# An attention and experts kernel: where a pair's side products stand between its rounds

**Profiler page.** How to read it: one execution, slowest core, us unless ns; L and a number is a source line. 1 busy time by engine, 2 the same in 40 slices (tenths; PEclk the granted TensorE clock), 3 DMA queues, 4 the chain that set the end, 5 groups by cost and what they waited for, 6 DMA issues and landing times.

```text
span 691.6 us, 15594 instructions
## 1 busy us (share of the span) xinstructions
PE 597.2 (86%) x4988; PEld 470.3 (68%) x4994; DVE 371.4 (54%) x1039; ACT 296.8 (43%) x702; POOL 154.2 (22%) x171
## 2 busy tenths in 40 slices
PE   3688898888988888898998999999999999997575
PEld 2455665655656566565776777788999999996353
DVE  7647765694757659576656333222323323334386
ACT  1134655464544646455453311244444444443341
POOL 7400002024060411506041620012222222222000
PEclk9898999999999999999999999999999999999699
DMA  9849999001010000101000260036766667773932
GB/s 279 264 124 346 349 349 322 4 1 42 0 41 0 12 29 0 41 0 38 5 20 25 76 236 0 0 127 199 214 205 220 208 210 219 209 216 107 274 116 78
DMA packets 65773, 90.02 MB, mean 130 GB/s; under 512 B 5936, under 2 KB 46864, under 8 KB 65616
## 3 DMA queue, kind: packets, MB, share of 16 engines
q1 hardware_dynamic: 60368, 75.54, 35.8%
q0 software_dynamic: 5376, 14.11, 5.8%
HBM read 51.40 MB, written 38.22 MB: 130 GB/s over the span
## 4 chain that ended last, share of the span: by engine, by line
PE 41%; issue 25%; DVE 12%; POOL 9%; ACT 6%; DMA 3%; SPq 1%; DVEq 1%; POOLq 0%; ACTq 0%
PE ps L583 11%; PE ps L748 9%; POOL eod L573 7%; PE ps L666 3%; PE ps L696 3%; PE ps L624 3%; ACT arena L1017 3%; PE ps L701 3%; ACT arena L1057 2%; DMA arena<-in_patches 2%; DVE arena L1364 2%; POOL xrow L533 2%; PE ps L709 1%; POOL xrow L532 1%; PE ps L675 1%
## 5 line engine op out<-in xcount | busy, mean ns | idle before, releaser
L1017 ACT ACTIVATE arena<-ps 128x164 f32<-128x164 f32 (+4 forms) x320 | 146.7, 500 | 238.7 <-PE ps L666 66.1
L583 PE MATMUL ps<-arena 128*72 128x256 f32 (+5 forms) x264 | 77.0, 451 | 20.8 <-DMA arena<-in_patches 14.6
L942 PE MATMUL ps<-arena 128*128 128x128 f32 x768 | 93.8, 275 | 0.6 <-ACT arena L1017 0.6
L951 PE MATMUL ps<-arena 128*128 x384 | 91.0, 379 | 0.0
L942 PEld LDWEIGHTS ps<-arena 128*128 128x128 f32 x768 | 89.5, 192 | 0.9 <-ACT arena L1017 0.8
L573 POOL DMA_INDIRECT eod<-arena,backi x48 | 46.2, 963 | 188.0 <-DVE arena L1575 188.0
L1199 ACT ACTIVATE arena<-ps,eb1T 128x128 f32<-128x128 f32 x192 | 54.9, 368 | 70.3 <-PE ps L942 70.3
L583 PEld LDWEIGHTS ps<-arena 128*128 128x128 f32 (+1 forms) x264 | 49.2, 193 | 43.2 <-DMA arena<-in_patches 14.7
L748 PE MATMUL ps<-arena 128*128 128x256 f32 x304 | 69.9, 381 | 5.4 <-ACT arena L1017 4.9
L951 PEld LDWEIGHTS ps<-arena 128*128 128x128 f32 x384 | 69.1, 190 | 8.0
L1575 DVE TENSOR_TENSOR arena<-ps,arena 128x256 f32<-128x256 f32 x48 | 20.4, 425 | 99.4 <-PE ps L951 99.4
(11 more groups left out here) (194 smaller groups left out, 876.9 us busy)
## 6 DMA issues: line engine op xcount, KB each, us to landing
arena<-in_ew SPq DMA_DIRECT2D x56, 512.0 KB, 3.7
xg<-blank SPq DMA_DIRECT2D x21, 1088.0 KB, 12.9
arena<-xg SPq DMA_DIRECT2D x48, 136.0 KB, 2.9
arena<-eod SPq DMA_DIRECT2D x8, 512.0 KB
out<-arena SPq DMA_DIRECT2D x16, 128.0 KB
arena<-in_patches SPq DMA_DIRECT2D x1, 1296.0 KB
arena<-eod SPq DMA_DIRECT2D x8, 144.0 KB
arena<-in_eb SPq DMA_DIRECT2D x1, 1024.0 KB, 8.8
```

The source lines that it names most:

```text
L583: last = pe.matmul(o, a, b, start=(n == 0), stop=(n == len(pairs) - 1))
L942: last = pe.matmul(ps[:, 1 + p, m * 128:(m + 1) * 128], w1[p][:, k, m * 128:(m + 1) * 128], tokT[p][:, k, :], start=(k == 0), stop=(k == 1))
L951: last = pe.matmul(ps[:, 4 + p, 0:D], hidT[p][:, k, :], w, start=(k == 0), stop=(k == 3))
L1017: return act.activation(o, i_, ACT.Copy)
```

**Old kernel.**

| | before |
|---|---|
| median of 3 runs | 692.61 us (692.33 to 695.95) |
| the profiled execution's own time, its span | 693.5 us, 691.6 us |
| TensorE busy (matmuls) | 597.2 us, 86% of the span |
| VectorE, ScalarE, GpSimd busy | 371.4, 296.8, 154.2 us |
| TensorE busy from 105 to 330 us, five stretches of 45 us | 37.8 to 39.1 us of each |
| one pair in the middle, its four rounds (243.26 to 284.25 us) | 41 us |
| the squarings, in the chain that ended last | from about 395 to 450 us |

**Computes.**

```python
h = concat([patches(x) @ W, w[x_txt]], axis=1)            # (16, 164, 256)
z = layernorm(h)
c_kv = z @ W_dkv.T;  q = z @ W_dq.T @ W_uq.T               # latents of 128, heads of 16
attn = softmax(causal(q_lat @ c_kv.T / 4))                 # 16 heads, 164 x 164
h = h + heads(attn @ c_kv, v_eff)
xn = layernorm(layernorm(h)) * gamma + beta                # norm before and inside the feed-forward part
abel = gelu(xn @ abel_w + abel_b)
logits = xn @ gate_w + gate_b;  topw, topi = top_k(logits, 2)
moe = sum over the two experts e of softmax(topw) * (gelu(xn @ ew1[e] + eb1[e]) @ ew2[e] + eb2[e])
for i in range(3): moe = moe @ expm(gens[i])               # 256 x 256 rotations
gate = sigmoid(concat([abel, moe]) @ gc_w + gc_b)
out = h + layernorm(h) + abel * (1 - gate) + moe * gate
```

**Change tried.**

- Products of the neighbouring pairs move to a place between a round's scores and the transposes of the round before's probabilities: `turn_x` (round 0), the y transposes of the texts (round 1), the query half of the heads (round 2) and `values`, now the next pair's (round 3); in the last pair two of three `horner` products.
- `turn_xn` and `abel_and_gate` of a pair move from the round 3 of the next pair to the round 0 of the pair behind that one, `pick_experts` to its round 3, and `ranks` and `find_slots` one pair later as well, into the round 0 of the pair after. The copy of xn's transpose moves from ScalarE to VectorE.
- ScalarE takes `probs` directly behind the copies of y, ahead of the copies of latents and keys; VectorE takes the next pair's first norm in round 3.
- The text probabilities of both samples are transposed ahead of the patches'. Four bodies instead of two stand outside the loop over pairs. Horner's third step moves into the last pair; the gate and routing of pair 6 stand behind the loop, and the last two horner steps come ahead of the last pair's gate.

```diff
         def pair_loop(eng, body):
-            body(0, 0, True, False)
-            with eng.Fori(0, (PAIRS - 2) // 2) as i:
+            body(0, 0, 0)
+            body(1, 1, 1)
+            with eng.Fori(0, (PAIRS - 4) // 2) as i:
                 for u in range(2):
-                    body(2 * i + (1 + u), (1 + u) % 2, False, False)
-            body(PAIRS - 1, (PAIRS - 1) % 2, False, True)
+                    body(2 * i + (2 + u), u, MIDDLE)
+            body(PAIRS - 2, 0, PAIRS - 2)
+            body(PAIRS - 1, 1, PAIRS - 1)
...
             finish_rows(0)
             for c in range(1, PAIRS):
                 finish_rows(c)
-                send_rows(c - 1)
+                if c < PAIRS - 1:
+                    send_rows(c - 1)
+            send_rows(PAIRS - 2)
             send_rows(PAIRS - 1)
...
-            def turn_probs(rp):
-                turn_texts(0, rp)
-                turn_patches(0, rp)
-                turn_patches(1, rp)
-                turn_texts(1, rp)
...
-            def ranks(c, bank, at):
+            def ranks(c, bank, at, alone):
                 pe.wait_ge(s_rt_m, c + 2)
                 flat = counts[:].rearrange("p u e -> p (u e)")
-                pe.matmul(ps[:, bank, at:at + 3 * E], ones[:], flat[:, 0:3 * E], start=True, stop=False,
+                pe.matmul(ps[:, bank, at:at + 3 * E], ones[:], flat[:, 0:3 * E], start=alone, stop=False,
...
-            def abel_and_gate(c):
-                for u, at, bank in ((0, PROWS, 6), (1, PROWS + 128, 7), (2, 0, 4)):
+            def abel_and_gate(c, banks, y_count=None):
+                pe.wait_ge(s_xnT_cp, c + 1)
+                for (u, at), bank in zip(((0, PROWS), (1, PROWS + 128), (2, 0)), banks):
                     n = ROWS[u]
+                    if u == 2 and y_count is not None:
+                        pe.wait_ge(s_yt, y_count)
                     last = acc(ps[0:n, bank, 0:D + E], [(xnT[:, k, at:at + n], wag[:, k, :]) for k in range(2)])
...
+            def before_texts(j, k, par, at):
                 n = 4 * j + k
-                a = j + 1
-                c = j - 1
-                no_prev = first and k == 0
+                a, c, e = j + 1, j - 1, j - 2
+                q = 2 * n - 2
+                last = at == LAST
+                if k == 0:
+                    if not last:
+                        if at == 0:
+                            pe.wait_ge(s_k0_cp, 1)
+                            pe.wait_ge(s_k1_cp, 1)
+                        turn_x(a)
+                    else:
+                        pe.wait_ge(s_x_scaled, 2)
+                        horner(5, (0, 1), (6, 7))
+                    if at > 1:
+                        pe.wait_ge(s_yt, q)
+                        turn_xn(e, par, 4)
+                if k == 1 and at:
+                    pe.wait_ge(s_yt, q)
+                    pe.wait_ge(s_ag_ev, e + 2)
+                    turn_y_texts(1 - par, 6)
+                if k == 2 and not last:
+                    pe.wait_ge(s_lat_cp, a + 1)
+                    heads_t(wuq, lat[:, 0, :], 6, s_q_mm)
+                if k == 2 and last:
+                    pe.wait_ge(s_hr_ev, 3)
+                    horner(4, (0, 1), (6, 7))
+                if k == 3 and not last:
+                    pe.wait_ge(s_k0_cp, a + 1)
+                    pe.wait_ge(s_k1_cp, a + 1)
+                    values(a, 6)
+                if k == 3 and last:
+                    pe.wait_ge(s_hr_ev, 6)
+                    horner(3, (0, 1), (6, 7))
...
+            def after_values(j, k, par, at):
+                n = 4 * j + k
+                a, c, e = j + 1, j - 1, j - 2
+                q = 2 * n - 2
+                last = at == LAST
+                if k == 0 and at == 0:
+                    pe.wait_ge(s_q_cp, 1)
+                    values(0, 4)
+                if k == 0 and at > 1:
+                    abel_and_gate(e, (6, 7, 4), q + 1)
+                if k == 1:
+                    if not last:
+                        pe.wait_ge(s_xT_cp, a + 1)
+                        latents(a)
+                    else:
+                        horner(5, (2,), (6,))
+                    if at:
+                        pe.wait_ge(s_yt, q + 1)
+                        turn_y_patches(1 - par, 4)
+                if k == 2 and not last:
+                    pe.wait_ge(s_q_cp, a + 1)
+                    heads_t(ket, lat[:, 1, :], 6, s_k_mm)
+                if k == 2 and last:
+                    horner(4, (2,), (6,))
+                if k == 3 and last:
+                    horner(3, (2,), (6,))
...
                 score(n, par, k, 0)
-                if k == 1 and not first:
-                    pe.wait_ge(s_yt, q)
-                    pe.wait_ge(s_v_cp, j + 1)
-                    turn_y(1 - par, TEXTS_45)
+                if k == 0 and at > 1:
+                    ranks(j - 3, 0, RANKS, False)
                 score(n, par, k, 1)
+                before_texts(j, k, par, at)
                 if not no_prev:
                     pe.wait_ge(s_probs, n)
                     after(pe, s_yt, q)
-                    if last and k:
-                        pe.wait_ge(s_hr_ev, 2 * k - 1)
-                    if k == 0:
-                        pe.wait_ge(s_ag_ev, c + 1)
+                    if k == 0 and at > 1:
+                        pe.wait_ge(s_xnT_cp, e + 1)
...
-                    turn_probs(rp)
-                    if k == 1 and not first:
-                        ranks(j - 2, 0, RANKS)
-                    weigh_values(q, 0, prev_par, pg)
-                    weigh_values(q + 1, 1, prev_par, pg)
-                if k == 0:
-                    if first:
-                        pe.wait_ge(s_k1_cp, 1)
-                    if not last:
-                        turn_x(a)
-                    after(pe, s_yt, q + 2)
-                    values(j)
-                    if last:
-                        pe.wait_ge(s_x_scaled, 2)
-                        horner(5, (0,), (6,))
-                if k == 1:
-                    if not last:
-                        latents(a)
-                    if not first:
-                        pe.wait_ge(s_yt, q + 1)
-                        turn_y(1 - par, PATCHES_4)
-                    if last:
-                        horner(5, (1, 2), (7, 6))
-                if k == 2 and last:
-                    horner(4, (0, 1), (6, 7))
-                if k == 2 and not last:
-                    heads_t(wuq, lat[:, 0, :], 6, s_q_mm)
-                    pe.wait_ge(s_yt, q + 2)
-                    heads_t(ket, lat[:, 1, :], 4, s_k_mm)
-                if k == 3:
-                    if not first:
-                        turn_xn(c, 1 - par)
-                    pe.wait_ge(s_yt, q + 2)
-                    if last:
-                        horner(4, (2,), (5,))
-                    if not first:
-                        pe.wait_ge(s_xnT_cp, c + 1)
-                        abel_and_gate(c)
+                        if at == 0:
+                            pe.wait_ge(s_v_cp, 1)
+                        else:
+                            pe.wait_ge(s_ag_ev, e + 2)
+                    if k == 2 and at:
+                        pe.wait_ge(s_y_ev, 2 * c + 2)
+                    turn_texts(0, rp)
+                    turn_texts(1, rp)
+                    before_patches(j, k, at)
+                    turn_patches(0, rp)
+                    turn_patches(1, rp)
+                    weigh_values(q, prev_par, pg)
+                after_values(j, k, par, at)
...
             lp = (PAIRS - 1) % 2
+            pe.wait_ge(s_yt, q)
+            turn_xn(PAIRS - 2, 0, 4)
+            pe.wait_ge(s_shifted, n)
+            ranks(PAIRS - 3, 0, RANKS, True)
             pe.wait_ge(s_probs, n)
-            pe.wait_ge(s_yt, q)
+            pe.wait_ge(s_xnT_cp, PAIRS - 1)
+            turn_texts(0, 1)
+            turn_texts(1, 1)
+            pe.wait_ge(s_hr_ev, 9)
+            turn_patches(0, 1)
+            turn_patches(1, 1)
+            weigh_values(q, lp, 3)
+            abel_and_gate(PAIRS - 2, (6, 7, 4), q + 1)
+            pe.wait_ge(s_yt, q + 2)
+            turn_y_texts(lp, 1)
+            turn_y_patches(lp, 3)
             pe.wait_ge(s_ag_ev, PAIRS)
-            pe.wait_ge(s_hr_ev, 6)
-            turn_probs(1)
-            ranks(PAIRS - 2, 0, RANKS)
-            weigh_values(q, 0, lp, 3)
-            weigh_values(q + 1, 1, lp, 3)
-            pe.wait_ge(s_yt, q + 2)
-            turn_y(lp, TEXTS_45)
-            turn_y(lp, ((2, PATCHES_AT, 6),))
+            horner(2, range(3), (5, 6, 7))
+            horner(1, range(3), (5, 6, 7))
+            pe.wait_ge(s_y_ev, 2 * PAIRS - 1)
+            turn_xn(PAIRS - 1, lp, 1)
+            pe.wait_ge(s_slots_ready, PAIRS - 1)
+            ranks(PAIRS - 2, 0, RANKS, True)
+            pe.wait_ge(s_y_ev, 2 * PAIRS)
+            abel_and_gate(PAIRS - 1, (1, 2, 3))
+            pe.wait_ge(s_ld_eb1, 16)
```

(258 more changed lines are left out.)

52 lines of the change are left out of this document (22 added, 30 removed).

**Forecast.** TensorE was taken to set the time to the end of the squarings, its work almost unchanged. 16 us gained in the pairs less 5 us more idle time behind the loop gave 11 us gained: 682 us, range 671 to 692.

**Effect.** Slower: a run takes 1.2% more time than it did.

The kernel takes 701.01 us after the change (median of 4 runs, 700.19 to 701.91) and 692.47 us before: the ratio is 1.0116, with a 95% interval of 1.0079 to 1.0152. It is slower by 1.2%, where 682 us was predicted. The profiled execution took 700.19 us with a span of 698.3 us, 6.7 us more than the 691.6 us of before.

The account below looks back on a forecast made before the run.

Parts of the forecast that it names:

- 16 us gained in the loop: Pairs' loop: 1.4 us in each of four middle pairs, about 3.5 in each of two early, some 3 in first and last.
- 5 us lost at the end: Behind the loop: last gate and its routing lose the final horner step beside them, charged 5 us more idle time.
- What bounds the kernel: From first pair to the end of the squarings: TensorE sets the time, no other engine near as busy.
- The waits that go: TensorE, 60 to 420 us: about 43 us of waits; most of 14.6 us for exponentials ahead of transposes should go.
- The new waits of round 0: Round 0: TensorE waits some 2.5 us for ranks inside the scores, and about 0.8 us for xn's copy on VectorE.
- The step that failed: Loop: TensorE's work stays almost unchanged, so its waiting counts; after new waits, 1.4 us gained in each of four middle pairs.
- The feared way to the slower side: Round 0: VectorE's longer list delays shifts, scores wait some 2 us more per pair; 700 us. Slower by over 0.5%: 0.09.

**Why the prediction was wrong.**

It said 682 us by 16 us gained in the loop and 5 us lost at the end. Measured from the traces: 3.5 us gained up to round 3 of the last pair, 10.6 us lost from there to the second squaring. The main cause is one new wait of TensorE in round 0 of five pairs (2.4 us on average), ahead of the ranks, the products that count the chosen experts, and the half clock that followed each time: with only the ranks moved to the next round the kernel took 679.28 us instead of 701.01 us.

- **What bounds the kernel: right.** TensorE set the time up to the end of the squarings, and behind that the two kernels are alike.
- **The waits that go: right one by one, too high in sum.** The 14.6 us ahead of the transposes, the copies ahead of the gate's products and all but one wait for GpSimd's xn left the list. But two kinds of wait came that the sum does not have, for ScalarE's copies: up to round 3 of the last pair 5.4 us ahead of `values` and 5.2 us in the weighing of the values. In that stretch TensorE's idle time fell by 4.0 us (42.2 to 38.2), where all of the 16 us was to come from less waiting.
- **The new waits of round 0: right in size.** 2.5 us were expected for the ranks inside the scores, and 2.4 us on average were measured in five pairs (12.1 us), up to 2.9 us. For xn's copy 0.8 us were expected and 1.0 us came.
- **The step that failed: the change "leaves its work almost as it was, so what counts is its waiting", and from it "that leaves 1.4 us gained in each of four middle pairs".** The sum has no term for the clock; the four pairs (3 to 6) lost 3.5 us together in place of gaining 5.6 us. Behind the 2.7 us of idle time in round 0 the granted clock is 0.50 for 8.4 us, just where the transposes of xn and of the probabilities stand, and round 0 took 16.9 us. With the same wait filled by transposes that nothing uses, it took 13.6 us at full clock: 3.3 us of such a round are the clock. In the last of the five pairs that have the wait it was 2.0 us; one of the five could not be compared, as its clock fell for another reason, and with 3.3 us for it the clock's part is some 15 us, an estimate. With only the ranks moved to the next round, where they wait for nothing, round 0 took 10.9 us, pair 5 took 36.05 us in place of 41.26 us, and its products kept TensorE busy for 32.1 us in place of 35.7 us. The whole kernel took 679.28 us, 22 us less than with the change as it stands (not run side by side; the spans of the two profiles differ by 22.5 us, and 22.9 us of it had come by round 3 of the last pair). In that run the gate and the choice of experts still come a pair later; not the delay but this one wait, with the clock behind it, is the main cause of the measured slowdown.
- **What was luck in it.** Without the lower clock in round 0 the loop would have gained some 18.5 us (3.5 and 15), close to the 16 us forecast, but in the change as it stands idle time fell by only 4.0 us. Some 8 us of it are clock as well: in the kernel before the gate's twelve products ran at the lower clock in five pairs and took 4.60 us each time, 2.92 us in the one pair at full clock. A row read before the change, 4.37 us for eleven of them, had already shown it. What makes up the rest was not taken apart.
- **The end: right in kind, half the size.** 5 us were charged and 10.6 us came. The last gate, the choice of experts of two pairs and the last ranks have no Horner step beside them; four waits of 8.8 us follow each other, and from 383.7 to 402.5 us the granted clock is 0.66 on average, where it was 1.00 in the same work before. The first squaring still pays for it with 2.0 us. With two Horner steps put back into their old places the end became 4.5 us shorter, with the ranks in either round. Of the remaining 6 us, three waits of 4.7 us (for GpSimd's xn, the choice of experts of pair 6 and xn's copy) and 1.5 us of the gate's products at the lower clock can be read in that run; no run took these waits away.
- **The feared way to the slower side did not come.** VectorE's longer list did not hold up the shifts: in the whole loop the scores waited for a shift once, 1.9 us, against 7.5 us in five waits before. That its 700 us lie next to the measured 701 us is luck, and they do not follow from its terms: 2 us in each of eight pairs and 5 us at the end would make about 714 us.

Added up, the clock in round 0 (15 us) and the end (5.6 us more than charged) make some 21 us. Between the 11 us forecast as gained and the 7.1 us lost in the traces lie 18 us; the loop's gain apart from that clock, which came out above the forecast, makes up the difference.

**What to carry to other kernels.**

Before a product is moved ahead, list what it waits for in the other engines' order, not only in its own: here the ranks stood in the middle of the scores, while the choice that they read came behind a shift and a norm on VectorE. Cost such a wait at its length plus what the granted clock takes from the work behind it, read from a stretch of the same trace at the lower level; here the trace of before had one, the gate's products at 4.60 and 2.92 us. Whether the fall comes is a chance of its own. Where a wait goes, the time of the work behind it can change too, so busy time is not a constant of the sum. And work that can go anywhere, like the Horner steps here (4.5 us), belongs beside the serial chain that nothing else covers, not ahead of it.

**What the runs showed of the hardware that was not expected.**

The length of one wait did not tell whether the clock falls. In round 1 of pair 1 the kernel after and the kernel with only the ranks moved to round 1 run the same instructions, and the scores wait equally long for a shift. The wait and the 3 us behind it, kernel after:

```profile
87.51 0.28 PE L647 MATMUL ps<-maskb,identb 128*128 128x256 bf16 x1 [1.93 <-DVE arena L1378]
```

```profile
87.50:90.50 3.00, 2.99 (x45) 2.80 (x46) 0.29 (x1) 1.62 (x2) 0.00 (x0) 1.00 1.13 351
```

The same with the ranks moved:

```profile
87.58 0.40 PE L647 MATMUL ps<-maskb,identb 128*128 128x256 bf16 x1 [1.94 <-DVE arena L1378]
```

```profile
87.60:90.60 3.00, 3.00 (x33) 2.54 (x34) 0.00 (x0) 1.58 (x2) 0.00 (x0) 0.50 1.13 350
```

The round takes 8.9 us in the one and 10.4 us in the other. In the same way waits of 2.09 and 2.00 us for xn's copy (pairs 3 and 4, ranks moved) left the clock at 1.00, and waits of 2.07 and 2.00 us in the same places, with two Horner steps put back at the end as well, were followed by 0.50 and cost 1 us each; in the kernel before it fell behind 0.64 and 0.90 us with 0.8 us of work between. The 2.67 us of the change as it stands were followed by 8.4 us at 0.50. So a trace gives the price of a fall, and these runs do not show what decides whether it comes.

VectorE's smallest instructions took many times their length while GpSimd worked on the last pair's normalized rows. The choice of experts of pair 6, timeline of VectorE in the kernel after, and GpSimd at the same time:

```profile
380.21 1.53 DVE L1433 TENSOR_TENSOR counts<-counts 128x8 f32<-128x8 f32 x1
381.67 0.29 DVE L1435 MAX8 best<-logit 128x8 f32<-128x8 f32 x3
381.99 1.63 DVE L1437 TENSOR_TENSOR gap<-best 128x3 f32<-128x3 f32 x1
...
395.12 0.17 DVE L1433 TENSOR_TENSOR counts<-counts 128x8 f32<-128x8 f32 x1
```

```profile
380.18 1.54 POOL L536 TENSOR_TENSOR xrow<-arena,gam 128x768 f32<-128x768 f32 x1 [9.21 <-DVE arena L1414]
381.80 1.80 POOL L537 TENSOR_TENSOR xrow<-xrow,bet 128x768 f32<-128x768 f32 x1
```

The addition of two rows of 8 elements took 1.53 us beside GpSimd and 0.17 us alone, and each of the two long ones ends where a GpSimd instruction does; the search for the maximum, with one input, kept its 0.29 us. A cast and a copy behind them, with one input too, took 0.60 and 0.56 us in place of 0.17 us, and they also end with a GpSimd instruction. The whole choice took 6.0 us instead of 2.4 us, and the ranks behind it waited 1.64 us. The Trainium skill's page "SBUF — State Buffer" (SBUF: two separate sides) says that VectorE and GpSimd share a pair of ports as an exclusive lock, which VectorE needs for an instruction with two SBUF inputs or in a two-port mode, and that the loser waits for the whole instruction; the rows with two inputs agree, and whether the cast and the copy ran in such a mode no run shows.
